# A chunked gated delta-rule layer on eight cores: inverse root left in PSUM, the output gate on GpSimd, values copied first on ScalarE, far products of the newest block in two parts

### What does this kernel compute?

```python
def step(S, xs):
    q_t, k_t, v_t, a_t, b_t = xs
    Sk = jnp.einsum('bhvk,bhk->bhv', S, k_t)
    S = a_t[..., None] * S - (b_t[..., None] * (Sk - v_t))[..., None] * k_t[:, :, None, :]
    o_t = jnp.einsum('bhvk,bhk->bhv', S, q_t)
    return (S, o_t)
...
_, o = lax.scan(step, S0, (tfirst(q), tfirst(k), tfirst(v), tfirst(a), tfirst(beta)))
...
mu = o.mean(-1, keepdims=True)
var = ((o - mu) ** 2).mean(-1, keepdims=True)
o = (o - mu) * lax.rsqrt(var + 1e-05) * ln_g + ln_b
g = jax.nn.sigmoid(x @ Wg.T).reshape(B_, T_, H, DV)
o = (o * g).reshape(B_, T_, H * DV)
return o @ Wo.T
```

### What does the change do?

- The inverse root of a chunk is written by Exp into its own PSUM bank `p_o`, not into SBUF; its scaling by VectorE (`scale_chunk`) reads it there, one operation of 128x512 at x = 2 and x = 6 in place of two at x = 3 and x = 7. The shift is a ScalarE activation (`shift`, x = 3 and 7), the gate a GpSimd multiplication (`gate_out`, x = 4 and 7). The last chunk keeps both operations on VectorE.
- ScalarE copies the turned and the older values of a group before it copies a chunk out, squares it or takes its root. Copy and squares are at x = 0 and 4, the root at x = 1 and 5 (it was at x = 2 and 6). The variance matmul moves from x = 1 and 5 to x = 0 and 4.
- At the end of a block the first half of the packed values has a signal of its own, the second half waits for the scaling of chunk 2k, no longer for its root, and the far products of the newest block run in two parts, the first before VectorE's copy.
- The aging of older blocks (128x1024 each) moves from VectorE to GpSimd. The reduction by the far keys at x = 3 is split between x = 3 and x = 5.
- GpSimd prepares a chunk in fewer, wider operations and a group or two earlier.

The counting of semaphores that goes with this is left out below.

```diff
@@ -298,7 +298,6 @@
         far_kq = dots_flat[:, 3 * 8 * P:5 * 8 * P].rearrange("p (c l j) -> p c l j", c=2, l=LANES)
         wo = dots_flat[:, 0:H * D].rearrange("p (h d) -> p h d", h=H)
         square = dots_flat[:, 5 * 8 * P:5 * 8 * P + CH * LANES]
-        inverse = dots_flat[:, 5 * 8 * P + CH * LANES:5 * 8 * P + 2 * CH * LANES].rearrange("p (x l) -> p x l", l=LANES)
         centring = beta[0][:, 0, :]
         PIECES = H // 2
...
@@ -349,7 +348,8 @@
         q_added, q_summed = counts("q_added"), counts("q_summed")
         centring_made, squared, var_psum, logged, rooted = (counts(k) for k in ("centring_made", "squared", "var_psum", "logged", "rooted"))
-        scaled, gated = counts("scaled"), counts("gated")
+        scaled, shifted, gated, gated_last = (counts(k) for k in ("scaled", "shifted", "gated", "gated_last"))
+        far_added = counts("far_added")
         out_psum, added = counts("out_psum"), counts("added")
         p_proj = [[g.banks[3 * p + i] for i in range(3)] for p in range(2)]
...
@@ -703,17 +703,11 @@
                         far_out.wait(dve, 2 * k)
                         reduced.wait(dve, marks[0])
                         reduce_by(far_keys(N, CH), since_chunk[0][:, N:CH], t0 + N, t0 + CH)
-                    if k and x == 3:
+                    if k and x in (3, 5):
+                        first, last = (CH, CH + 2 * N) if x == 3 else (CH + 2 * N, ROWS)
                         block_step.wait(dve, k)
                         reduced.wait(dve, marks[0])
-                        reduce_by(far_keys(CH, ROWS), since_block[:, 0:CH], t0 + N, t0 + N + CH)
-                        if k < BLOCKS - 1:
-                            block_done.wait(dve, k)
-                            packed_psum.wait(dve, packs_before(k - 1, PER_BLOCK) + 1)
-                            for src in range(k):
-                                if src < k - 1:
-                                    block_aged.wait(dve, 1)
-                                block_aged.rise(dve.tensor_tensor(block_u[:, src], block_u[:, src], bcast(since_block[:, CH], 2, ROWS), ALU.mult))
+                        reduce_by(far_keys(first, last), since_block[:, first - CH:last - CH], k * ROWS + first, k * ROWS + last)
                 def query(n):
...
@@ -729,18 +723,19 @@
                     u_spread.wait(dve, n + 1)
                     q_multiplied.rise(dve.tensor_tensor(q_prod[n % 2][:, 0:3, 0:3 * LANES], queries[:, 0:3, 0:3 * LANES], aged_u, ALU.mult))
-                def normalise(m, l0, l1):
+                def scale_chunk(m, l0=0, l1=LANES):
                     rooted.wait(dve, m + 1)
-                    part = slice(l0, l1)
-                    o = residual(m * CH, (m + 1) * CH)[:, :, part]
-                    z = lanes_g[:, part, m * CH:(m + 1) * CH].rearrange("p l x -> p x l")
-                    scaled.rise(dve.scalar_tensor_tensor(o, o, ln[:, 0:1], inverse[:, :, part], ALU.mult, ALU.mult))
-                    normals[0] += 1
-                    scaled.wait(dve, normals[0])
-                    gated.rise(dve.scalar_tensor_tensor(o, o, ln[:, 1:2], z, ALU.add, ALU.mult))
-
-                normals = [0]
+                    o = residual(m * CH, (m + 1) * CH)[:, :, l0:l1]
+                    inverse = p_o[m % 2][:, :].rearrange("p (x l) -> p x l", l=LANES)[:, :, l0:l1]
+                    scaled.rise(dve.scalar_tensor_tensor(o, o, ln[:, 0:1], inverse, ALU.mult, ALU.mult))
+
+                def gate_last(l0, l1, done):
+
+                    scaled.wait(dve, done)
+                    o = residual(T - CH, T)[:, :, l0:l1]
+                    z = lanes_g[:, l0:l1, T - CH:T].rearrange("p l x -> p x l")
+                    gated_last.rise(dve.scalar_tensor_tensor(o, o, ln[:, 1:2], z, ALU.add, ALU.mult))
                 centring_made.rise(dve.tensor_scalar(centring, g.ident[:, :], 1.0 / HD, None, ALU.subtract))
                 weigh_rows(0)
...
@@ -758,19 +753,17 @@
                         lift_queries(n)
                     if block_end:
                         wait_far_laid(dve)
-                        packed_psum.wait(dve, packs_before(k, PER_BLOCK) + 1)
+                        packed_psum.wait(dve, packs_before(k, PER_BLOCK) + 2)
                         packed_by_dve.rise(dve.tensor_copy(packed_u[0][:, 4:8], p_o[0][:, :].rearrange("p (w v) -> p w v", v=P)))
                     reduce_later(n)
                     query(n)
                     if n + 1 < GROUPS:
                         weigh_rows(n + 1)
-                    if x == PER_BLOCK - 1:
-                        normalise(2 * k, 0, LANES)
-                    if k and x == PER_CHUNK - 1:
-                        normalise(2 * k - 1, 0, LANES)
+                    if x % PER_CHUNK == 2 and n > PER_CHUNK:
+                        scale_chunk(n // PER_CHUNK - 1)
                 for b in range(B):
-                    normalise(CHUNKS - 1, b * H, (b + 1) * H)
-
+                    scale_chunk(CHUNKS - 1, b * H, (b + 1) * H)
+                    gate_last(b * H, (b + 1) * H, CHUNKS + b)
                 for b in range(2):
                     out_psum.wait(dve, b + 1)
                     added.rise(dve.tensor_tensor(g.x[:, b:b + 1, :], g.x[:, b:b + 1, :],
...
@@ -807,13 +800,10 @@
                     d = lanes_d[:, :, m * CH:(m + 1) * CH].rearrange("p l (g x) -> p g x l", x=N)
                     for r in steps:
                         between_step.wait(pool, 3 * m + r - 1)
-                        for g0 in range(0, PER_CHUNK, 4 // r):
-                            gs = slice(g0, g0 + 4 // r)
-                            ins = pool.tensor_tensor(
-                                between[f][:, gs, r, 0:r * LANES].rearrange("p g (i l) -> p g i l", l=LANES),
-                                between[f][:, gs, r - 1, 0:r * LANES].rearrange("p g (i l) -> p g i l", l=LANES),
-                                bcast(d[:, gs, r], 2, r), ALU.mult)
-                        between_step.rise(ins)
+                        between_step.rise(pool.tensor_tensor(
+                            between[f][:, :, r, 0:r * LANES].rearrange("p g (i l) -> p g i l", l=LANES),
+                            between[f][:, :, r - 1, 0:r * LANES].rearrange("p g (i l) -> p g i l", l=LANES),
+                            bcast(d[:, :, r], 2, r), ALU.mult))
                 def prepare_group(m):
                     f = m % 2
...
@@ -846,9 +836,7 @@
                 def prepare_block(k):
                     chunk_step.wait(pool, 4 * (2 * k + 2))
-                    for t0, t1 in ((0, 4), (4, 8), (8, 12), (12, CH + 1)):
-                        ins = pool.tensor_tensor(since_block[:, t0:t1], since_chunk[1][:, t0:t1], bcast(since_chunk[0][:, CH], 1, t1 - t0), ALU.mult)
-                    block_step.rise(ins)
+                    block_step.rise(pool.tensor_tensor(since_block[:, :, :], since_chunk[1][:, :, :], bcast(since_chunk[0][:, CH], 1, CH + 1), ALU.mult))
                 def spread(m):
...
@@ -906,6 +894,18 @@
                                 into_block(g, for_half(after[1], g - 4, g - 3))
                         if x == 6:
                             block_done.rise(into_block(6, for_half(after[1], 2, 3)))
+
+                def age_block(k, src):
+
+                    if src == 0:
+                        packed_psum.wait(pool, packs_before(k - 1, PER_BLOCK) + 2)
+                    block_aged.rise(pool.tensor_tensor(block_u[:, src], block_u[:, src], bcast(since_block[:, CH], 2, ROWS), ALU.mult))
+
+                def gate_out(m):
+
+                    shifted.wait(pool, m + 1)
+                    o, z = (lanes[:, :, m * CH:(m + 1) * CH] for lanes in (lanes_v, lanes_g))
+                    gated.rise(pool.tensor_tensor(o, o, z, ALU.mult))
                 def lift_far_queries(k, i):
...
@@ -936,20 +936,25 @@
                             lift_far_queries(k, i)
                     if m + 1 < CHUNKS:
                         if x % PER_CHUNK == 0:
+                            prepare_group(m + 1)
+                        elif x % PER_CHUNK == 1:
+                            prepare_chunk(m + 1)
+                            if k and x == 1:
+                                prepare_block(k)
                             prepare_between(m + 1, (1, 2))
-                        elif x % PER_CHUNK == 1:
+                        elif x % PER_CHUNK == 2:
                             prepare_between(m + 1, (3,))
-                            prepare_group(m + 1)
-                        elif x % PER_CHUNK == 2:
-                            prepare_chunk(m + 1)
-                            if k and x == 2:
-                                prepare_block(k)
-                            if x == 6:
-                                prepare_after(m + 1)
-                                spread(m + 1)
-                        elif x == 3:
                             prepare_after(m + 1)
                             spread(m + 1)
+                    if 0 < k < BLOCKS - 1:
```

(79 more changed lines are left out.)

### Where does the old version spend its time?

The page is one execution under the profiler, slowest core; times in us unless marked ns, Lnnn a source line. Parts: engine busy times, 40 slices in busy tenths (PEclk is TensorE's granted clock), DMA queues, the critical chain, the costliest instruction groups (busy, mean ns, idle before and its releaser), DMA issues. The chain is left out here.

```text
span 767.4 us, 11148 instructions; the slowest of 8 cores (759.0 to 767.4 us)
## 1 busy us (share of the span) xinstructions
PE 615.7 (80%) x3720; PEld 440.0 (57%) x3720; DVE 411.5 (54%) x1276; ACT 271.7 (35%) x783; POOL 204.5 (27%) x374
## 2 busy tenths in 40 slices
PE   3999997777767757867684898789789898099997
PEld 2777775446446524744473455578555555077775
DVE  3766664778695876487612565511254575232222
ACT  1666665344224313331503564511043374021110
POOL 0243337664834646172001191000100100000000
PEclk9999998686788587768885586989876899589999
DMA  4343422653211212124006920097000000000000
GB/s 114 124 145 125 144 91 76 131 117 103 77 67 55 72 56 61 51 80 140 1 0 101 170 92 2 1 305 271 1 1 1 1 1 1 25 1 0 1 1 14
DMA packets 29075, 54.08 MB, mean 70 GB/s; under 512 B 17973, under 2 KB 19895, under 8 KB 27960
## 3 DMA queue, kind: packets, MB, share of 16 engines
q1 hardware_dynamic: 29018, 53.37, 24.6%
HBM read 50.47 MB, written 1.44 MB: 68 GB/s over the span
## 5 line engine op out<-in xcount | busy, mean ns | idle before, releaser
L552 DVE SCALAR_TENSOR_TENSOR a_acc<-bank,a_scalars,a_acc 128x254 f32<-128x254 f32 (+2 forms) x144 | 59.1, 471 | 30.5 <-ACT a_acc L968 30.2
L1125 PE MATMUL bank<-a_xnT,a_wbuf 128*128 128x256 f32 x320 | 73.7, 386 | 0.0
L1125 PEld LDWEIGHTS bank<-a_xnT,a_wbuf 128*128 128x128 f32 x320 | 61.4, 194 | 9.5 <-issue 1.5
L1161 PEld LDWEIGHTS bank<-a_head,a_beta 128*128 128x128 f32 x256 | 42.9, 246 | 5.8 <-DVE a_head L730 4.2
L2129 DVE TENSOR_TENSOR e_hidden<-e_gated,bank 128x256 f32<-128x256 f32 x28 | 11.8, 421 | 62.8 <-PE bank L2190 62.7
L1161 PE MATMUL bank<-a_head,a_beta 128*128 128x128 f32 (+3 forms) x256 | 41.4, 318 | 2.3 <-DVE a_head L730 2.1
L2145 ACT ACTIVATE e_gated<-bank 128x256 f32<-128x256 f32 x28 | 10.8, 384 | 73.1 <-PE bank L2182 70.8
L1249 PE MATMUL bank<-g_ident,a_aged 128*128 128x128 f32 x28 | 10.4, 371 | 30.3 <-DVE a_aged L654 23.7
L1200 PE MATMUL bank<-a_spread_near,a_xn 64*128 64x128 f32 (+1 forms) x128 | 27.5, 517 | 7.7 <-ACT a_xn L1027 7.6
L794 POOL TENSOR_TENSOR a_head<-a_head,a_beta 128x256 f32<-128x256 f32 x16 | 12.9, 808 | 77.3 <-ACT a_head L986 77.3
L1200 PE MATMUL bank<-g_moe_down,a_xn 64*128 64x512 f32 x64 | 21.5, 781 | 13.1 <-ACT a_xn L1032 11.6
(11 more groups left out here) (317 smaller groups left out, 1513.0 us busy)
## 6 DMA issues: line engine op xcount, KB each, us to landing
a_rows<-near_groups SPq DMA_DIRECT2D x30, 512.0 KB, 4.0
a_wbuf<-in_a_w SPq DMA_DIRECT2D x16, 640.0 KB, 4.0
w_moe_gate<-in_e_wg SPq DMA_DIRECT2D x1, 3584.0 KB, 14.3
w_moe_up<-in_e_wu SPq DMA_DIRECT2D x1, 3584.0 KB, 25.1
g_moe_down<-in_e_wd SPq DMA_DIRECT2D x1, 3584.0 KB, 34.5
a_far_dots<-in_m_codes SPq DMA_DIRECT2D x8, 384.0 KB, 4.6
w_moe_gate<-in_m_scales SPq DMA_DIRECT2D x24, 128.0 KB, 9.7
a_dots<-in_a_wo SPq DMA_DIRECT2D x1, 2048.0 KB, 10.1
```

What stands on the lines that cost most here:

```text
L552: conv_step.rise(dve.scalar_tensor_tensor(acc[p][:, c, :, late:], bank[:, :, 0:T - late], scalar(h, 4 * c + j), acc[p][:, c, :, late:], AL ...
L1125: ins = pe.matmul(o, w[:, c, i * P:(i + 1) * P], xnT[:, c, :], start=(c == 0), stop=(c == KT - 1))
L1161: return pe.matmul(o, centring, rhs, start=first, stop=last)
```

### What were the times without the change?

| what | value |
|---|---|
| median of 3 runs | 770.13 us (769.26 to 783.38) |
| profiled execution, its own time | 769.19 us |
| span of the slowest core (core 2), and of all | 767.4 us (759.0 to 767.4) |
| granted TensorE clock, mean of the cores | 0.830 to 0.838 |
| busy over the span: PE, DVE, ACT, POOL | 80%, 54%, 35%, 27% |
| first and last `age` of the recurrence (core 2) | 135.3 us, 375.2 us |

### What was expected?

The prediction took one chain of VectorE, TensorE and ScalarE, group after group, to bound the recurrence. Its sum was 770.1 - 18 - 6.6 + 5 = about 750.5 us; predicted 751 us, 742 to 761 in 8 of 10 cases.

### Faster or slower?

Change in run time: -1.2%.

The changed kernel takes 761.0 us (median) beside 770.8 us for the kernel before, a ratio of 0.9875 with a 95% interval of 0.9845 to 0.9904. That is 9.8 us less by the medians, where 19 were forecast. One of the four executions of either kernel was slow (783.4 and 801.5 us, the latter with a granted clock of 0.75 to 0.77 on cores 4 to 7), and the ratio goes by the other three.

The account below looks back on a forecast made before the run.

Parts of the forecast that it names:

- x = 3 of blocks 1 to 3: Largest term: shorter VectorE chain and earlier older copy save about 6, 7 and 5 us in blocks 1, 2 and 3, 18 together.
- give-back of 3 + 2 us: Scaling before a base at x = 2 and 6 costs 3 us; GpSimd slowing VectorE where both run costs 2 us.
- two causes: In block 2 at x = 3: 5.1 us of aging and normalise off VectorE; older copy ahead of table loads, some 2.9 us.
- Block ends: At three block ends, no second-pack wait and half the far products ahead of VectorE's copy: 2.2 us each, 6.6 together.
- The wait of the second pack for Exp: At the three block ends the second pack waited 1.25 us for Exp; the change was to remove this.
- The far products in two parts: At block ends, 64 far matmuls took 3.69 us after both copies; half would now run ahead of VectorE's copy.
- Scaling ahead of a base: Scaling at x = 2 and 6 takes 1.27 us before a base, mostly with TensorE binding behind it; 3 us given back.
- GpSimd beside VectorE: GpSimd gets gates and aging, off the chain, but slows VectorE where both run; 2 us given back.
- The way to "not faster": GpSimd's load at x = 1 to 3 delays aged values, TensorE's clock drops: about 25 us eaten, 772 us; within 2%: 0.30.

### Why the forecast had the right direction and twice the size

**The measured outcome.** The kernel got 9.8 us faster by the medians (ratio 0.9875), where 19 were forecast. By the mean of the cores the recurrence, the part that was changed, got 12.0 us shorter and the parts ahead of and behind it 3.3 us longer. The gain comes from x = 3 of blocks 1 to 3: these three steps took 45.7 us before and 21.9 us after. The main cause of the missing half is one wait in block 0: ScalarE stood 10.58 us (core 4; 6.6 to 10.1 us on the others) in front of the squares of chunk 0, which are written to the place that a DMA of far dots still reads, and the copies of older and turned values that the next group needs stood behind it. That step took 12.9 us in place of 6.0. With the squares written elsewhere, and nothing else changed, it took 4.9 us, the recurrence fell by a further 8.0 us (5.9 us without the end of block 2, where the granted clock differed), and the ratio was 0.9818, a gain of 14 us in place of 9.6 by the ratios. So this wait is the largest single term of what is missing: 6.9 us by the step on all cores, and 4.4 us by the kernel's time, where the intervals of the two ratios overlap.

**Step by step:**

- *x = 3 of blocks 1 to 3, forecast at 18 us.* Right in its mechanism, and it gave more: 23.8 us at x = 3 by itself. The steps from x = 2 and 6, where the forecast had its give-back of 3 + 2 us, grew by 4.8 and 1.6 us, so that all of these come to 17.4 us less where 13 were forecast. The base behind x = 3 of block 2 had come 4.9 us after TensorE's product; it comes 0.5 us after it now. The forecast named two causes, work on VectorE and the older copy behind the table loads. Put back by itself, the delay of the copy (in block 2 it came 4.4 us after the `age` of its group in place of 2.7, and 5.0 us in the kernel before) cost 6.6 us at x = 3 and, with 3.7 us more at the end of block 2, where the clock was lower, the whole gain (ratio 1.0001). Put back by themselves, shift and gate on VectorE cost 1.8 us there and the aging 0.9 us (0.4 and 0.5 in blocks 1 and 2). So the copy is the largest of the pieces that were put back singly. They add up to 9.3 us and not to 23.8. With the base only 0.5 us behind the product, VectorE and TensorE bind almost evenly there, and it is likely, though not shown, that what one gives up is gained only if the other is early too. The split among all pieces was not isolated.
- *Block ends, forecast at 2.2 us each, 6.6 in all.* 5.1 us were measured, but not in that way, and that the sum comes near is partly luck. The wait of the second pack for Exp, 1.25 us at the end of block 1, was taken for all three ends; at the end of block 2 of the kernel before, the packs ran without a gap. The far products in two parts gained little: at the end of block 2 on core 0 VectorE's copy ended at 315.11 us and the first part started at 314.52, some 0.6 us ahead of that. The 3.69 us that the forecast took for the 64 far products was their time at the lower clock; in the changed kernel they took 2.01 us at the end of block 1. Most of the gain is at the end of block 1, 12.8 to 8.7 us, where the granted clock also rose, from 0.73 to 1.00 (medians). Of this, 1.3 us are VectorE's gate, which the forecast had counted at x = 3 alone: with shift and gate back on VectorE this end took 10.0 us, and the base followed the gate, 1.4 us behind the far products, as it did on core 0 in the kernel before. The end of block 2 stood at 16.6 before and 16.4 us after on the mean, but as 12.9 us on four cores and 18.9 to 20.3 on the other four.
- *Scaling ahead of a base, forecast to give back 3 us.* Right in kind and about right in size. With the scaling on 2 of 32 lanes the recurrence got 4.4 us shorter on cores 0 to 3 (2.9 us at x = 6, and 1.5 us net at x = 2 and 3), and 3.7 us by the mean of all eight.
- *GpSimd beside VectorE, forecast at 2 us.* The effect is there, but its sum was not isolated; for the aging, the offload and its price nearly cancel. The aging of 128x1024 on GpSimd takes 2.12 us, and the VectorE operation beside it took 2.16 us in place of 0.45. Cutting wide operations that prepare a chunk on GpSimd into narrow ones left the recurrence where it was (228.2 beside 228.4 us). By the Trainium skill, "GPSIMD Engine Reference", section 2 (Architecture), GpSimd's SBUF ports are shared with VectorE; the trace agrees, with 2.16 us beside 0.45.
- *Nothing forecast for block 0.* This is the step that failed. The forecast counted what the earlier root wins at x = 3 and said nothing of the squares, which move one group ahead with it. It did not look at what the squares wait for, `if m == 0: wait_far_laid(act)`, and so put at nothing a term that measured 6.9 us. Before, that wait cost ScalarE 2.20 us on core 2, behind the copies of its group, and ended when the DMA did, at 169.42 us. Moved one group earlier, the same wait starts a group sooner but can't end sooner (172.06 us on core 4), and it now stands ahead of the copies.
- *The steps from x = 1 and 5 of blocks 1 to 3, and from x = 4 of all blocks,* got 4.0 us longer together, and the parts outside the recurrence 3.3 us. The forecast left these out. The second half of the far reduction stands at x = 5 now. At x = 4 of block 3, 0.9 us are the shift on ScalarE and the gate on GpSimd: with both back on VectorE that step took 6.0 us as before, and 6.9 us in the changed kernel. The rest was not isolated.
- *The way to "not faster", 772 us: GpSimd's new load delays the aged values, and TensorE is granted a lower clock.* It did not come about. The granted clock over the recurrence, mean of the cores, was 0.745 before and 0.743 after.

**The range** of 742 to 761 us just reached the measured 761.0, which is luck; the forecast gain of 19 us was twice the measured one. Without the one wait, the ratio of 0.9818 stands for 757 us.

**What the clock adds.** The kernels with one thing edited differ also in a place that five of the six edits left as it was, the end of block 2: 12.9 us at the full clock (2.4 GHz) and 20.3 us at half of it (1.2 GHz), with the same instructions. The time of the kernel is that of the slowest of eight cores. In the changed kernel that was core 4, with 20.3 us at this end and a span of 759.8 us; but the clock elsewhere counts too, as core 5, with 18.9 us here, had a span of 748.0 us and core 1, with 12.9 us, had 754.7 us. What decides the level for a core was not found; in the group before, TensorE had been granted a mean of 0.74 and 0.75 on cores 0 and 2, and 0.71 on cores 4 and 6. For this reason the steps, and not the kernel times, carry the readings above.

### What carries over to other kernels?

When work moves to an earlier place in an engine's order, look first at what it waits for, not only at how long it runs: a DMA wait that was short and behind the chain can become long and stand ahead of it. When two engines bind almost evenly, taking work from one gains only what the other leaves, so look for an early operation that delays the other engine, here a copy behind table loads. A tile used again while a transfer still reads it orders the engines as a semaphore does, and another free place for it can be worth much: here 4.4 us of the kernel by the ratios, beside 9.6 us for the whole rearrangement.

### What did the runs show of the hardware?

- A VectorE multiplication of 128x288 with both inputs in SBUF took 0.45 us alone, 0.77 us beside short GpSimd operations and 2.16 us beside one GpSimd operation of 2.12 us. A like one with one input in PSUM stayed at 0.42 to 0.45 us in all 32 groups (core 0), also beside a GpSimd operation of 1.19 us.
- Ln followed by Exp loaded a table each time, 1.28 us for either, in the kernel before, in the changed one and on spare data. By the Trainium skill, "ScalarE: Activation LUTs", section "Table sets: the hidden batching unit", one set has both functions and needs one load; here the traces differ, with two loads for every root.
- The clock of TensorE at the same place of the program was 0.50 on some cores and 1.00 on others of one execution, and moved that step between 12.9 and 20.3 us.
